# Relu and square on ScalarE, a threshold search with another chain, and small tables on a second DMA queue, in a two-block transformer kernel

### Which function is being tuned?

```python
def expert_layer(x, Wr, br, W_up, b_up, W_down, b_down):      # E = 8 experts, twice in the kernel
    k = n_tok // E                                            # 4096 / 8 = 512 tokens for each expert
    Sm = softmax(xf @ Wr + br)
    G_t, idx_t = top_k(Sm.T, k)                               # each expert takes its 512 likeliest tokens
    mid = silu(tokens @ W_up[group] + b_up[group])
    return zeros.at[idx].add(G * (mid @ W_down + b_down))

def channel_mix(x, W_r, W_k, W_v, mu_r, mu_k):                # twice in the kernel
    x_prev = x shifted by one token
    xr = mu_r * x + (1 - mu_r) * x_prev
    xk = mu_k * x + (1 - mu_k) * x_prev
    return sigmoid(xr @ W_r.T) * (square(relu(xk @ W_k.T)) @ W_v.T)

x = x + 0.5 * expert_layer(layernorm(x));  x = x + talking_heads(layernorm(x))
x = x + 0.5 * expert_layer(layernorm(x));  x = x + 0.5 * channel_mix(layernorm(x))
x = x + linear_attention(layernorm(x));    x = x + 0.5 * channel_mix(layernorm(x))
```

### What was edited?

In `channel_mix`, relu (from PSUM) and square move to ScalarE, around the copy of the transposed tokens; `mixed_ready` is split into `xk_ready` and `xr_ready`, xk is mixed first, psK waits for xk alone; at the start the first mix comes before the second normalise; mu and the three weights are issued on ScalarE's queue. In `route`, the candidate of a round is no longer stored: the count forms it from the lower bound `at(k)` and `rise` in its own instruction (max or add, then compare, with the sum as a side result); the next lower bound is computed while TensorE sums, and after the sum only one operation stands before the next count. The ident matrix and the 8 tables are issued on ScalarE's queue, the 8 parts of x alone on SyncE's. In `talking_heads`, the 26 loads are split: the raw weights on their own semaphore, six tables on ScalarE's queue, and 18 that are needed later (`POSTS`) on SyncE's; the squares of the weights are computed first and their maxima are taken before the tables are waited for.

Cut to its core (declarations of semaphores and tiles are left out):

```diff
@@ -210,10 +211,6 @@
                 load(0)
-                for n, m in enumerate((mu_r, mu_k)):
-                    sp.dma_start(mu[:, n, :], m).then_inc(weights_in, 16)
-                for n, wt in enumerate((w_r, w_k, w_v)):
-                    sp.dma_start(w[:, n], wt.rearrange("(c p) d -> p c d", p=P)).then_inc(weights_in, 16)
                 for n in range(1, CHUNKS):
...
@@ -249,16 +246,15 @@
                 dve.wait_ge(diff_ready, n + 1)
-                for m, mixed in enumerate((xr, xk)):
+                for m, mixed, ready in ((1, xk, xk_ready), (0, xr, xr_ready)):
                     for c in range(KC):
                         last = nc.vector.scalar_tensor_tensor(
                             mixed[:, slot, c, :], diff[:, c, :], mu[:, m, c:c + 1], xT[:, slot, c, 0:CHUNK], ALU.mult, ALU.add)
-                last.then_inc(mixed_ready, 1)
+                    last.then_inc(ready, 1)
             def step(n, slot, left):
                 dve.wait_ge(k_done, n + 1)
-                dve.wait_ge(kact_ready, n + 1)
-                nc.vector.tensor_scalar(krelu[:, :, :], psK[:, :, :], 0.0, None, ALU.max).then_inc(krelu_ready, 1)
                 if left >= 2:
...
@@ -277,11 +273,11 @@
             statistics(1)
-            dve.wait_ge(transposed, 1)
-            normalise(1)
             dve.wait_ge(weights_in, 16 * 5)
             dve.wait_ge(edge_zero, 1)
             mix(0, 0)
+            dve.wait_ge(transposed, 1)
+            normalise(1)
             statistics(2)
...
@@ -292,13 +288,10 @@
                 pool.wait_ge(xT_ready, n + 2)
-                pool.wait_ge(mixed_ready, n + 1)
+                pool.wait_ge(xr_ready, n + 1)
                 nc.gpsimd.tensor_tensor(diff[:, :, :], xT[:, slot, :, 1:CHUNK + 1], xT[:, slot, :, 0:CHUNK], ALU.subtract).then_inc(diff_ready, 1)
             def step(n, slot, left):
-                pool.wait_ge(krelu_ready, n + 1)
-                pool.wait_ge(delta_ready, n + 1)
-                nc.gpsimd.tensor_tensor(kact[:, :, :], krelu[:, :, :], krelu[:, :, :], ALU.mult).then_inc(kact_ready, 1)
                 if left >= 1:
...
@@ -323,21 +315,34 @@
                 act.wait_ge(transposed, n + 1)
-                act.wait_ge(mixed_ready, n + 1)
+                act.wait_ge(xr_ready, n + 1)
                 if slot == 0:
                     nc.scalar.copy(xT[:, 1, :, 0:1], psT[:, :, CHUNK - 1:CHUNK])
                 nc.scalar.copy(xT[:, slot, :, 1:CHUNK + 1], psT[:, :, :]).then_inc(xT_ready, 1)
             def step(n, slot, left):
+                act.wait_ge(k_done, n + 1)
+                act.wait_ge(kact_ready, n + 1)
+                nc.scalar.activation(krelu[:, :, :], psK[:, :, :], ACT.Relu).then_inc(krelu_ready, 1)
                 if left >= 1:
                     copy_transposed(n + 1, 1 - slot)
+                act.wait_ge(krelu_ready, n + 1)
+                act.wait_ge(delta_ready, n + 1)
+                nc.scalar.activation(kact[:, :, :], krelu[:, :, :], ACT.Square).then_inc(kact_ready, 1)
                 act.wait_ge(r_done, n + 1)
                 act.wait_ge(delta_ready, n + 1)
                 nc.scalar.activation(gate[:, :, :], psR[:, :, :], ACT.Sigmoid).then_inc(gate_ready, 1)
             act.sem_inc(xT_ready, 1)
             act.sem_inc(gate_ready, 1)
+            act.sem_inc(kact_ready, 1)
+            if x_in is not None:
+                w_r, w_k, w_v, mu_r, mu_k = sources[0:5]
+                for n, m in enumerate((mu_r, mu_k)):
+                    nc.scalar.dma_start(mu[:, n, :], m).then_inc(weights_in, 16)
+                for n, wt in ((1, w_k), (0, w_r), (2, w_v)):
+                    nc.scalar.dma_start(w[:, n], wt.rearrange("(c p) d -> p c d", p=P)).then_inc(weights_in, 16)
             copy_transposed(0, 0)
...
@@ -353,7 +358,7 @@
             def step(n, slot, left):
-                pe.wait_ge(mixed_ready, n + 2)
+                pe.wait_ge(xk_ready, n + 1)
                 for d in range(KC):
...
@@ -361,6 +366,7 @@
                 pe.wait_ge(gate_ready, n + 1)
+                pe.wait_ge(xr_ready, n + 2)
                 for t in range(CT):
...
@@ -553,7 +561,8 @@
         free2 = lambda n: n + 1
-        CONSTS = 9 + 2 * GI
+        CONSTS = 6
+        POSTS = 2 + 2 * GI
         UNITS = [("k", 0, 0), ("k", 1, 0), ("k", 0, 1), ("k", 1, 1), ("q", 0, 0), ("q", 1, 0), ("q", 0, 1), ("q", 1, 1)]
...
@@ -593,21 +602,15 @@
             bc = lambda a: a.partition_broadcast(P)
-            sp.dma_start(wraw, w_qkv.rearrange("(c p) d -> p c d", p=P)).then_inc(const_in, 16)
+            sp.dma_start(wraw, w_qkv.rearrange("(c p) d -> p c d", p=P)).then_inc(raw_in, 16)
             sp.dma_start(x[:, 0], rows_of(0)).then_inc(x_in[0], 16)
-            for dst, src in ((braw, bc(b_qkv)),
-                             (cost, cos.rearrange("(t p) f -> p t f", p=P)),
-                             (sint, sin.rearrange("(t p) f -> p t f", p=P)),
-                             (wpre[:, 0, :], w_pre[0:P, :]), (wpre[:, 1, :], w_pre[P:DIM, :]),
-                             (wpre_all.rearrange("p (h g) -> p h g", h=HEADS), bc(w_pre.rearrange("(h r) g -> h r g", r=HD)[:, 0, :])),
-                             (bout[:, :], bc(b_out)),
-                             (wabs, bc(w_post_all))):
-                sp.dma_start(dst, src).then_inc(const_in, 16)
+            for dst, src in ((wabs, bc(w_post_all)), (bout[:, :], bc(b_out))):
+                sp.dma_start(dst, src).then_inc(post_in, 16)
             for i in range(GI):
                 rows = slice(i * HEADS, (i + 1) * HEADS)
-                sp.dma_start(wpost16[rows, :], w_post.rearrange("(g i) h -> i g h", i=GI)[i]).then_inc(const_in, 16)
+                sp.dma_start(wpost16[rows, :], w_post.rearrange("(g i) h -> i g h", i=GI)[i]).then_inc(post_in, 16)
                 own = same_token[i, :].rearrange("(h r i) -> h r i", r=RT, i=GR)[:, i // GR, :]
-                sp.dma_start(samet[rows, :].rearrange("p (h i) -> p h i", i=GR), own.partition_broadcast(HEADS)).then_inc(const_in, 16)
+                sp.dma_start(samet[rows, :].rearrange("p (h i) -> p h i", i=GR), own.partition_broadcast(HEADS)).then_inc(post_in, 16)
             for h in range(HEADS):
...
@@ -738,6 +741,8 @@
             nc.vector.memset(ones, 1.0).then_inc(const_ready, 1)
+            dve.wait_ge(raw_in, 16)
+            nc.vector.tensor_tensor(square, wraw[:, :, 0:2 * DIM], wraw[:, :, 0:2 * DIM], ALU.mult).then_inc(squares_ready, 1)
             dve.wait_ge(x_in[0], 16)
...
@@ -746,8 +751,10 @@
+            dve.wait_ge(norm2_done, 1)
+            nc.vector.tensor_reduce(norm2[:, :], psX[:, :, :], AX_X, ALU.max).then_inc(norm2_ready, 1)
             dve.wait_ge(const_in, 16 * CONSTS)
-            nc.vector.tensor_tensor(square, wraw[:, :, 0:2 * DIM], wraw[:, :, 0:2 * DIM], ALU.mult).then_inc(squares_ready, 1)
             nc.vector.tensor_copy(cos_rows, cost.unsqueeze(2).broadcast_to([P, BT, HEADS, HALF])).then_inc(rows_ready, 1)
...
@@ -757,9 +764,6 @@
-            dve.wait_ge(norm2_done, 1)
-            nc.vector.tensor_reduce(norm2[:, :], psX[:, :, :], AX_X, ALU.max).then_inc(norm2_ready, 1)
             dve.wait_ge(norms_ready, 1)
...
@@ -803,6 +807,7 @@
             rope(0, 3)
+            dve.wait_ge(post_in, 16 * POSTS)
             nc.vector.tensor_tensor(wpost, wpost16.unsqueeze(2).broadcast_to([P, HEADS, GR]),
...
@@ -973,6 +979,13 @@
+            for dst, src in ((cost, cos.rearrange("(t p) f -> p t f", p=P)),
+                             (sint, sin.rearrange("(t p) f -> p t f", p=P)),
+                             (braw, b_qkv.partition_broadcast(P)),
+                             (wpre_all.rearrange("p (h g) -> p h g", h=HEADS), w_pre.rearrange("(h r) g -> h r g", r=HD)[:, 0, :].partition_broadcast(P)),
+                             (wpre[:, 0, :], w_pre[0:P, :]), (wpre[:, 1, :], w_pre[P:DIM, :])):
+                nc.scalar.dma_start(dst, src).then_inc(const_in, 16)
             act.wait_ge(xn_transposed, 1)
...
@@ -1680,22 +1694,13 @@
         def _(sp):
-            if ident is not None:
-                sp.dma_start(g.ident[:, :], ident).then_inc(ident_in, 16)
-            else:
+            if ident is None:
                 sp.sem_inc(ident_in, 16)
             def load(n):
                 sp.dma_start(x[:, n * CT:(n + 1) * CT, :],
                              x_in[n * CHUNK:(n + 1) * CHUNK, :].rearrange("(t p) d -> p t d", p=P)).then_inc(chunk_in[n], 16)
-            load(0)
-            for dst, src in ((wr[:, :, :], w_r.rearrange("(c p) e -> p c e", p=P)), (br[:, :], b_r.partition_broadcast(P)),
-                             (tri_sb[:, :], tri), (same[:, :], same_expert),
-                             (segment[:, :], seg.partition_broadcast(P)), (tokp[:, :], tok_p),
-                             (iota_row[:, :], iota128.partition_broadcast(P)),
-                             (tokt[:, :, :].rearrange("p e t -> p (e t)"), tok_t.partition_broadcast(P))):
```

(70 more changed lines are left out.)

### What did one profiled run look like?

The page is one execution under the profiler, slowest core; times in us unless marked ns, Lnnn a source line. Parts: engine busy times, 40 slices in busy tenths (PEclk is TensorE's granted clock), DMA queues, the critical chain, the costliest instruction groups (busy, mean ns, idle before and its releaser), DMA issues. The chain is left out here.

```text
span 3550.6 us, 110514 instructions
## 1 busy us (share of the span) xinstructions
PE 3146.5 (89%) x44404; PEld 1926.3 (54%) x44404; DVE 2502.7 (70%) x5308; ACT 2069.2 (58%) x3153; POOL 1104.1 (31%) x1378
## 2 busy tenths in 40 slices
PE   3696899999999999999999999999972996788868
PEld 1574555555655555655555565555541774544436
DVE  6512787887688788788888868788856216466677
ACT  2120487887588788667878858787841221245521
POOL 1522333333333333333333333333311434301015
PEclk7698999999999999999999999999985998998889
DMA  4333000000000000000000000000013332000001
GB/s 151 85 82 67 6 3 1 3 1 2 16 4 1 1 3 1 4 15 4 1 1 3 3 3 3 3 1 1 4 57 95 76 64 77 1 1 0 0 1 48
DMA packets 74529, 79.39 MB, mean 22 GB/s; under 512 B 14608, under 2 KB 69312, under 8 KB 74304
## 3 DMA queue, kind: packets, MB, share of 16 engines
q1 hardware_dynamic: 62080, 60.08, 5.4%
q0 software_dynamic: 12288, 17.05, 2.8%
HBM read 51.68 MB, written 29.62 MB: 23 GB/s over the span
## 5 line engine op out<-in xcount | busy, mean ns | idle before, releaser
L1055 PE MATMUL at_logits<-at_k_hi,at_q_hi 128*128 128x512 f16 x2048 | 781.5, 382 | 28.7 <-issue 15.5
L933 ACT ACTIVATE at_p_full<-at_logits,at_nmax,at_iscale 128x1024 f32<-128x1024 f32 x512 | 616.5, 1204 | 302.4 <-DVE at_nmax L669 297.3
L1055 PE MATMUL at_logits<-at_k_lo,at_q_hi 128*128 128x512 f16 x2048 | 776.8, 379 | 0.0
L1055 PE MATMUL at_logits<-at_k_hi,at_q_lo 128*128 128x512 f16 x2048 | 776.7, 379 | 0.0
L874 POOL TENSOR_TENSOR at_q_lo<-at_q_full,at_q_hi 128x256 f16<-128x256 f32 x512 | 343.8, 672 | 1160.4 <-DVE at_q_hi L658 1156.0
L682 DVE SCALAR_TENSOR_TENSOR at_p_lo<-at_p_full,at_rsum,at_p_hi 128x1024 f16<-128x1024 f32 x512 | 656.9, 1283 | 8.3 <-ACT at_p_hi L939 6.8
L939 ACT ACTIVATE at_p_hi<-at_p_full,at_rsum 128x1024 f16<-128x1024 f32 x512 | 597.0, 1166 | 11.9 <-DVE at_rsum L677 11.9
L943 ACT COPY at_a<-at_mixed 128x512 f32 (+1 forms) x1024 | 543.4, 585 | 14.2 <-PE at_mixed L1071 14.2
L664 DVE TENSOR_REDUCE at_top<-at_logits 128x1 f32<-128x512 f32 x512 | 352.9, 689 | 210.6 <-PE at_logits L1055 176.3
L1067 PEld LDWEIGHTS at_mixed<-at_wp_hi,at_p_hi 64*128 64x128 f16 x8192 | 358.3, 95 | 234.3 <-ACT at_a L943 183.8
L1067 PE MATMUL at_mixed<-at_wp_hi,at_p_hi 64*128 64x64 f16 x8192 | 418.7, 191 | 14.3 <-ACT at_a L943 12.7
(11 more groups left out here) (271 smaller groups left out, 4335.0 us busy)
## 6 DMA issues: line engine op xcount, KB each, us to landing
moe_x_wdown<-in_W_down SPq DMA_DIRECT2D x16, 640.0 KB
rows_scratch<-moe_r_rows SPq DMA_DIRECT2D x2, 4224.0 KB, 15.0
moe_x_wup<-in_W_up SPq DMA_DIRECT2D x8, 682.0 KB, 5.1
moe_r_x<-in_x SPq DMA_DIRECT2D x8, 512.0 KB, 9.0
at_x<-x_scratch SPq DMA_DIRECT2D x4, 1024.0 KB, 5.2
x_scratch<-at_x SPq DMA_DIRECT2D x32, 128.0 KB, 1.7
moe_r_x<-x_scratch SPq DMA_DIRECT2D x8, 512.0 KB, 8.6
last_x_residual<-x_scratch SPq DMA_DIRECT2D x8, 512.0 KB, 8.0
```

The source lines that it names most:

```text
L933: nc.scalar.activation(p_full[:, slot % 2, :], psL[:, slot % 2, :], ACT.Exp, bias=nmax[:, slot:slot + 1], scale=iscale[:, 0:1], accum_out= ...
L1055: last = nc.tensor.matmul(psL[:, slot % 2, keys], left[:, slot, c, :], right[:, c, keys], start=k == 0, stop=k == 5)
```

### What were the times without the change?

| | us |
|---|---|
| time, median of 3 runs | 3551.13 (3549.49 to 3552.82) |
| the profiled execution, its own time | 3552.36 |
| its span in the trace | 3550.6 |
| TensorE busy | 3146.5 (89%) |
| VectorE busy | 2502.7 (70%) |
| ScalarE busy | 2069.2 (58%) |
| GpSimd busy | 1104.1 (31%) |
| first and second `route` | 0.7 to 108, 2621.5 to 2728 |
| attention | 324 to 2621 |
| first channel mix starts | 2944.9 |

### What was predicted before the run?

Stages run serially, so gains add: the search bounded by VectorE and TensorE's exchange, channel mix by TensorE after the change, stage starts by loads. 22 + 17 + 8 + 8 = 55 us gives 3496 us, range 3482 to 3518 us.

### What happened to the run time?

Faster: a run takes 1.6% less time than it did.

The kernel takes 3495.98 us (median; 3494.63 to 3497.07) against 3551.47 us (3549.49 to 3552.82) on the same chip: a ratio of 0.9844 with a 95% interval from 0.9827 to 0.9861, 55.5 us less. The kernel is faster by 1.6%, clear of the interval. The prediction was 3496 us.

A forecast was written before the change was run, and what follows sets the result against it.

The forecast's parts named there:

- the search: Threshold search of both routes: fewer operations between sum and next count, 11 us a search, 22 us in the two.
- attention: Start of attention: VectorE waits 10.37 us for the last of 26 loads; 8 us expected back.
- the channel mix: Both channel mix stages: TensorE's idle time goes, 13 us, and about 2 us more at each start; 17 us.
- the heads of route: Start of routing: VectorE waits 6.83 us for x's second part, issued behind eight tables; 4 us back in each route.
- the reason given for the steady gain: Channel mix chunks: without GpSimd's square VectorE is less disturbed and xk comes earlier; about 1.1 us a chunk, 13 us.
- a mantissa round: Threshold search: the count can start at 54.39 instead of 54.83, 0.44 us less in each of 23 rounds.
- the operation that was meant to be free: Mantissa rounds of the search: the other operation, about 0.2 us with its wait, fits into VectorE's 0.28 us wait for TensorE.
- The exponent rounds: Threshold search: in 7 rounds two operations outlast the wait for TensorE, so half the gain, 0.22 us, was taken.
- The feared slow path of the new count: Threshold search: the new count might take 1.3 us instead of 0.48 us, costing 51 us and leaving about 3547 us.
- this idle time: Channel mix: TensorE idles 1.09 us for xk in a 12.57 us chunk; just that goes, in some 6 chunks a stage.
- the step that was named: Start of each channel mix stage: the first mix moves ahead, about 2 us gained at each start.

### Why was the prediction right?

The time came out where it was forecast, 3496.0 us against 3496 us, and the kernel got faster for four separate reasons that add up, since its stages run one after another. That it came out to the microsecond is luck. Two of the four terms were sized too large (the search by 2.7 us, attention by 2.0 us) and two too small (the channel mix by 3.0 us, the heads of route by 1.7 us), and the errors cancel. In the channel mix the reason given for the steady gain was, in the main, not the one that the traces show.

**The main cause.** Two terms carry 39 us of the 56.9 us of span: the threshold search (19.3 us) and the channel mix (20.0 us). In the search, the chain between a sum and the next count was cut from three one-column operations to one; with the old search alone put back, the kernel took 3516.3 us instead of 3496.0 us, and the stretch of the search 57.1 us in each route, as before. In the channel mix, GpSimd's square stood ahead of the difference that both mixes wait for, and so in the loop that set the pace of a chunk; with the square alone moved to ScalarE (relu left on VectorE) the kernel took 3494.5 us, as fast as the whole change, and with relu and square both put back 3508.5 us.

**The search, predicted 22 us, measured 19.3 us.** The prediction let a mantissa round (1.40 us) fall by 0.44 us, to 0.96 us, because its remaining operation fits into the wait for TensorE. It fell to 1.05 us: from the start of the count to the use of the sum it is 55.72 - 54.87 = 0.85 us, where it was 55.60 - 54.83 = 0.77 us before. With the operation that was meant to be free in it, this stretch is 0.08 us longer, in 23 rounds twice 3.7 us. TensorE starts its sum 0.55 us after the count in both kernels, so the 0.08 us lie between the sum and its use. The exponent rounds were undersized: 0.30 us less in each against 0.22 us, 1.1 us more in all. The feared slow path of the new count does not exist; it takes 0.48 us like the old.

**The channel mix, predicted 17 us, measured 20.0 us.** The prediction said that TensorE idles 1.09 us a chunk, that this idle time goes in some 6 chunks of each stage (13 us), that TensorE's own work holds the rest, and that each start gains 2 us (4 us). The starts of psK, the first product of a chunk, show where the 20.0 us lie, counted over both stages:

| stretch | before, us | after, us | difference |
|---|---|---|---|
| first memset to first psK | 18.34 + 13.78 | 15.66 + 11.98 | -4.5 |
| first psK to second | 13.80 + 14.59 | 14.03 + 13.07 | -1.3 |
| second psK to eighth | 74.48 + 74.48 | 67.30 + 67.29 | -14.4 |
| eighth psK to the end | 15.54 + 18.40 | 15.45 + 18.60 | +0.1 |

So the steady chunks gave 14.4 us where 13 us were forecast. A chunk fell by 12.57 - 11.21 = 1.36 us, in five of the six steps of each stage; the sixth took 11.61 us before and fell by 0.4 us. The idle column shows 1.09 us of this: before, from the start of psV to the next psK were 2989.83 - 2985.12 = 4.71 us, after 2950.42 - 2946.97 = 3.45 us, so the true gap was 1.26 us, and psK after a gap took 0.10 us longer than without one. The ends of matmuls are modelled in such a profile, so a gap that is counted from an end can be off. Starts a chunk apart, or starts on both sides of a gap, give the right figure. The Trainium skill, in "Perfetto Trace Analysis", says that the end of a matmul is estimated, not observed; by that the trace agrees.

The starts gave 4.5 us, about the 4 us forecast, but mostly not by the step that was named, mixing the first chunk before normalising the second. With that step kept and relu, square and the order of the mixes put back, first psK came only 0.3 us and 0.9 us earlier than before the change, and the two stages took 242.6 us against 243.4 us. Mixing xk first, with psK waiting for it alone, is the larger part: with xr first again, first psK waited 1.33 us longer in each stage.

**Why the chunk got shorter.** The prediction put it to VectorE, "less disturbed" without GpSimd's square. VectorE was disturbed: four normalisations took 4.99 us in a steady chunk before and 1.38 us while GpSimd was quiet; the median of one was 866 ns before, 407 ns after. But the rows of the kernel before show a loop through GpSimd's queue that closes in 12.57 us:

```profile
2979.20 1.22 DVE L272 SCALAR_TENSOR_TENSOR mix_delta<-mix_psV,mix_gate 128x1024 f32<-128x1024 f32 x1
...
2980.50 2.36 POOL L308 TENSOR_TENSOR last_x_residual<-last_x_residual,mix_delta 128x1024 f32<-128x1024 f32 x1 [0.17 <-DVE mix_delta L272]
...
2982.14 4.99 DVE L140 TENSOR_SCALAR mix_xn<-last_x_residual,last_ln_aggr,last_ln_rstd 128x256 f32<-128x256 f32 x4
2982.81 1.94 POOL L301 TENSOR_TENSOR mix_kact<-mix_krelu 128x1024 f32<-128x1024 f32 x1
2984.72 1.94 POOL L296 TENSOR_TENSOR mix_diff<-mix_xT 128x1024 f32<-128x1024 f32 x1
...
2987.05 1.40 DVE L254 SCALAR_TENSOR_TENSOR mix_xr<-mix_diff,last_mix_mu,mix_xT 128x512 f32<-128x512 f32 x2
...
2991.77 1.22 DVE L272 SCALAR_TENSOR_TENSOR mix_delta<-mix_psV,mix_gate 128x1024 f32<-128x1024 f32 x1
```

From start to start: delta to GpSimd's sum 1.30 us, sum to square 2.31 us, square to difference 1.91 us, difference to the first mix 2.33 us, mixes and statistics to the next delta 4.72 us. GpSimd's three operations follow one another without a pause, in the order of the program. With relu and square put back but xk mixed first, every one of these steps is the same and the chunk again 12.57 us, since the loop needs both mixes and does not care which comes first; xk came 1.33 us earlier, more than TensorE's gap, and bought nothing in steady chunks. Without the square the loop would take 12.57 - 1.91 = 10.66 us (an estimate from these rows), less than TensorE's 11.21 us, so TensorE became the limit, as was forecast. The stretched normalisations end 0.39 us after the difference, and only that much of the loop, at most, is theirs. The idle time shown on one engine is what is missing there, not what has to be moved to gain it.

The edits combine like this, in the sum of both stages: 242.6 us with relu, square and order all put back, 236.1 us with xk first, 223.2 us with the square on ScalarE too, 223.4 us with relu there as well. Taken the other way, relu and square on ScalarE but xr first took 226.6 us. So the square is worth 13 us (16 us together with relu, if xr comes first) and the order 3 to 6.5 us, all of the latter at the edges of the stages. The kernel took 3517.6, 3508.5, 3494.5, 3496.0 and 3498.7 us in these five.

The Trainium skill, in "SBUF — State Buffer" under "SBUF: two separate sides", says that GpSimd and VectorE share one pair of ports to SBUF, taken as an exclusive lock for the whole instruction, and that a VectorE operation in a faster mode that uses both ports is among those that wait. This trace agrees as far as it can: a normalisation of 128x256 takes 0.40 us alone and up to 2.07 us beside GpSimd's operations of 1.9 to 2.4 us, and the mixes, which met none of them, stayed at 0.74 us.

**The heads of route, predicted 8 us, measured 9.7 us; attention, predicted 8 us, measured 6.0 us.** The waits named in the prediction are the ones that shrank or went: 6.83 us for the second part of x in the first route, and 10.37 us for the last of 26 loads in attention. In the first route TensorE now waits for the last table until 14.8 us; in the second VectorE still waits 1.92 us for the second part of x, where it waited 5.90 us. In attention VectorE still waits 3.07 us for the last of the six tables, two of which were slow to issue; that wait ends 5.97 us earlier in the stage than the old one, which is the whole gain. Over the kernel the second queue is not what pays: with all tables back on SyncE's queue, but the first two parts of x ahead of them and the waits split the same way, the kernel took 3495.7 us. Stage by stage it does matter: the two heads of route then took 94.4 us together (90.5 us with the second queue, 100.1 us before), and attention 3.2 us less than with it. The Trainium skill, in "DMA: Bandwidth & Descriptors" under "Issuing engines are not separate DMA queues", says that two issuing engines save only the time of issuing; the times of the whole kernel agree with that, and no run separates the time of issuing from the order of the loads.

**What stays open.** The medians of the kernel after, of the one with only the square moved and of the one with a single queue lie within 1.5 us, less than their intervals (about 6 us to either side) can tell apart; that they gain alike rests on the stage times of their traces. Between six runs whose first route is the same code up to there, the store of its rows came between 44.9 and 47.0 us, so of the gain in the heads of route a microsecond or two is not resolved. Linear attention took 1.3 us less and each expert layer 0.3 to 0.4 us less, although the change does not touch them; seven runs with that same code took 359.9 to 361.6 us in linear attention (362.1 us before the change) and 215.6 to 216.7 us in the first expert layer, so most of this is no more than the spread between runs. Why the sum is used 0.08 us later in the new search was not tried. That the square slowed a chunk by its place in GpSimd's queue is read from the rows and from the waits in the program; no run left the square on GpSimd and put it behind the difference, or made GpSimd busy with work that nothing waits for, which would have separated the queue from the slower normalisations. Why a stage's start gained 1.5 us between the first and second psK in the second channel mix and lost 0.2 us in the first is open.

### What carries over to other kernels?

Before moving an operation to help the engine that shows the idle time, follow the loop that closes once a chunk, from start to start and through the queue of every engine. An operation that stands in a queue ahead of what the loop waits for is in the loop, and has to leave it or go behind; reordering what comes later in the loop helps at the edges of a stage and not in its steady chunks. An engine without a pause need not be the limit: its operations may be stretched into a wait. In a serial search across two engines, fold the operand's preparation into the count and move the rest behind it; what hides in the wait is nearly free, not free. Sort loads by who waits for them first and give each group its own semaphore before thinking of another queue.

### What did the runs show of the hardware?

- Small loads can be slow to issue: the same two tables of 8 KB took 7.12 us on ScalarE's queue beside SyncE's 18 loads, 3.02 us on SyncE's queue with no other queue in use, and 4.06 us there in the kernel before. Whether the queue or the company makes the difference was not separated.
- A float32 normalisation of 128x256 on VectorE takes 0.40 us with GpSimd quiet. Four of them, 1.38 us then, took 2.95 us beside GpSimd's difference, and 4.99 us (before) or 5.66 us (relu and square put back, xk first) beside its sum, square and difference.
- A count with a broadcast one-column operand, a second one as a scalar and a sum as a side result takes 0.48 us on 128x256, the same as the plain comparison with a sum. Relu, square and sigmoid on ScalarE needed no more table loads than sigmoid alone: two of 1283 ns in the two channel mixes before and after.
- TensorE's granted clock was 1.00 of full speed in the steady chunks of both kernels, so the pace there owes nothing to it.
